# First normalisation of the first stage: scaling on ScalarE, gamma on GpSimd, VectorE adds the residual rows

**Profiler page.** One profiled execution on the slowest core, in us unless ns is written; L12 is line 12 of the kernel. 1 busy time (PEld: TensorE's weight loads), 2 busy tenths in 40 slices (PEclk: granted clock), 3 DMA queues, 4 the chain that ended last, 5 costly groups with the idle time before them and its releaser, 6 DMA issues.

```text
span 856.7 us, 12643 instructions
## 1 busy us (share of the span) xinstructions
PE 833.5 (97%) x4670; PEld 498.6 (58%) x4670; DVE 562.6 (66%) x1149; ACT 423.0 (49%) x574; POOL 562.2 (66%) x366
## 2 busy tenths in 40 slices
PE   8998999999999999999999999999999999999994
PEld 4654655555556555555555555554578898885441
DVE  4798857667657678667677666675776845335553
ACT  3254466556545666544666553666374323423432
POOL 0354299999996999996999996999201063333444
PEclk9999999999999999999999999999999999999997
DMA  8212400100000300000200000105099011574320
GB/s 269 81 49 93 133 23 26 50 1 26 26 1 26 100 1 26 26 1 27 78 22 26 26 2 26 52 24 197 7 291 342 6 56 44 172 272 135 117 77 19
DMA packets 61309, 63.77 MB, mean 74 GB/s; under 512 B 4024, under 2 KB 51904, under 8 KB 61248
## 3 DMA queue, kind: packets, MB, share of 16 engines
q1 hardware_dynamic: 55008, 54.81, 20.3%
q0 software_dynamic: 2688, 6.31, 2.0%
q10 hardware_dynamic: 3552, 1.84, 0.7%
HBM read 44.83 MB, written 19.16 MB: 75 GB/s over the span
## 4 chain that ended last, share of the span: by engine, by line
PE 89%; DVE 7%; issue 1%; ACT 1%; POOL 1%; POOLq 0%; DVEq 0%
PE st L877 22%; PE av L914 22%; PE mx L862 6%; PE bg L1525 5%; PE bu L1525 4%; PE bt L1534 4%; PE bgu L1814 3%; PE misc L836 3%; PE misc L931 2%; PE bank_a L399 2%; PE bank_a L424 2%; PE bgu L1811 1%; PE br L1534 1%; PE misc L946 1%; PE mx L946 1%; PE by L1814 1%
## 5 line engine op out<-in xcount | busy, mean ns | idle before, releaser
L666 POOL TENSOR_TENSOR accG<-accG,probs 128x1024 f32<-128x1024 f32 (+1 forms) x170 | 404.3, 2378 | 27.2 <-ACT probs L688 10.7
L688 ACT ACTIVATE probs<-st 128x1024 f32<-128x1024 f32 (+1 forms) x208 | 212.7, 1026 | 131.3 <-PE st L877 126.7
L741 DVE TENSOR_REDUCE mxp<-mx 128x1 f32<-128x512 f32 x285 | 186.0, 684 | 9.6 <-PE mx L862 8.6
L914 PE MATMUL av<-probs,V 128*64 128x512 f32 (+1 forms) x832 | 189.1, 597 | 0.8 <-ACT probs L688 0.8
L862 PE MATMUL mx<-K_hi,Q_hi 64*128 64x512 f32 (+1 forms) x405 | 131.5, 367 | 0.0
L914 PEld LDWEIGHTS av<-probs,V 128*64 128x64 f32 (+1 forms) x832 | 57.8, 136 | 111.3 <-issue 94.0
L877 PE MATMUL st<-Q_hi,K_hi 64*128 64x512 f32 (+1 forms) x416 | 117.0, 453 | 1.3 <-ACT probs L688 1.3
L877 PE MATMUL st<-Q_lo,K_hi 64*128 64x512 f32 (+1 forms) x416 | 111.8, 399 | 0.0
L877 PE MATMUL st<-Q_hi,K_lo 64*128 64x512 f32 (+1 forms) x416 | 108.3, 392 | 0.0
L862 PEld LDWEIGHTS mx<-K_hi,Q_hi 64*128 64x128 f32 x405 | 66.4, 185 | 27.1 <-issue 12.2
L877 PE MATMUL st<-M,ones_r 64*128 64x512 f32 (+1 forms) x288 | 81.0, 396 | 0.0
(11 more groups left out here) (266 smaller groups left out, 1413.6 us busy)
## 6 DMA issues: line engine op xcount, KB each, us to landing
seed<-scratch_maxima SPq DMA_DIRECT2D x16, 512.0 KB, 3.8
w_gate_up<-in_gate_up SPq DMA_DIRECT2D x4, 2048.0 KB, 11.6
w_down<-in_down SPq DMA_DIRECT2D x2, 2048.0 KB, 9.1
scratch_sorted_x<-zero SPq DMA_DIRECT2D x6, 514.0 KB, 7.1
xs<-scratch_sorted_x SPq DMA_DIRECT2D x24, 128.5 KB, 2.6
scratch_base<-zero SPq DMA_DIRECT2D x6, 512.0 KB, 9.9
base<-scratch_base SPq DMA_DIRECT2D x24, 128.0 KB, 2.1
xring<-in_x SPq DMA_DIRECT2D x4, 512.0 KB, 8.8
```

The costliest lines, as they stand in the source:

```text
L666: pool.tensor_tensor(total[0:r], so_far[0:r], probs[0:r, place(S, t)], ALU.add).then_inc(g_add, 1)
L688: act.activation(probs[0:r, place(S, t)], st[g % 2][0:r, :], ACT.Exp, scale=DH ** -0.5).then_inc(a_probs, 1)
L741: dve.tensor_reduce(mxp[:, F % 2, h * QT + i, j:j + 1], bank[:, 0:kn], AX.X, ALU.max).then_inc(v_mx, 1)
L914: mm = pe.matmul(av[h * DH:(h + 1) * DH, :], V[0:r, t, (2 * p + h) * DH:(2 * p + h + 1) * DH], probs[0:r, place(S, t), h * QC:(h + 1) * QC ...
```

**Starting point.**

| what | value |
|---|---|
| median of 3 runs | 858.43 us |
| profiled execution | 858.52 us |
| span of its profile | 856.7 us |
| TensorE matmul busy | 833.5 us (97%) |
| VectorE busy | 562.6 us (66%) |
| ScalarE busy | 423.0 us (49%) |
| GpSimd busy | 562.2 us (66%) |

**Reference program.**

```python
h = einsum('bsd,ed->bse', x, W_in) + b_in
decay = exp(-softplus(log_A))
s = s * decay + B_p * h_t ; y_t = C_p * s           # scan over the 2048 rows
out = einsum('bse,fe->bsf', y, W_out) + b_out
attn = (out - mean(out)) * rsqrt(var(out) + eps) * gamma + beta
x = layernorm(x + attn)
x = layernorm(x + cross_attention(x, ctx))          # 8 heads of 64
x = layernorm(x + ffn(x))                           # shared part and 16 experts, top 1
```

**Patch.** The scaling `(z - mean) * rstd` of a tile becomes one ScalarE activation (`normalised`), with a bias -mean * rstd that GpSimd prepares with the reciprocal deviation (`first_shift`). GpSimd multiplies the tile by gamma (`scaled`). VectorE only adds the residual rows and takes the second statistics. The second statistics, shifts, second normalisation, transposes, query and maximum pieces of a tile all move one slot later in the list. GpSimd's steps are listed in a new order, and one load of the input shares a semaphore with another.

```diff
+        shift1 = sb("shift1", [P, TILES])
...
+        QUERY_AT = 17
...
-        def slots(out=None, key=None, val=None, norm_b=None, shifts=None, norm_c=None, tr=None, query=None, piece=None,
+        def slots(out=None, key=None, val=None, norm_b=None, shifts=None, norm_c=None, tr=None, scale=None, query=None, piece=None,
                   low=None):
 
 
@@ -124,22 +126,23 @@
             pieces = iter(range(PIECES))
             for t in range(len(kv) + 4):
                 do(out, t, TILES)
-                if t == 16:
+                if t == QUERY_AT:
                     do(query, 0, 1)
-                do(norm_b, t - 5, TILES)
-                if t % 4 == 1:
-                    do(shifts, (t - 9) // 4, G)
-                do(norm_c, t - 10, TILES)
-                do(tr, t - 12, TILES)
-                if t > 16:
+                do(norm_b, t - 6, TILES)
+                if t % 4 == 2:
+                    do(shifts, (t - 10) // 4, G)
+                do(norm_c, t - 11, TILES)
+                do(tr, t - 13, TILES)
+                if t > QUERY_AT:
                     do(piece, next(pieces, -1), PIECES)
                 if t < len(kv):
                     kind, u = kv[t]
                     do(key if kind == "k" else val, u, 16)
-                if t > 16:
+                if t > QUERY_AT:
                     do(piece, next(pieces, -1), PIECES)
                 if t < len(kv) and kv[t][0] == "k":
                     do(low, kv[t][1], 16)
+                do(scale, t - 4, TILES)
                 if t >= THREE_FROM:
...
                 pool.wait_ge(d_xring[g % 2], 16 * (g // 2 + 1))
                 for t in range(4):
-                    ins = pool.tensor_tensor(xring[:, g % 2, t], xring[:, g % 2, t], rows[:, 2, :], ALU.add)
-                    ins.then_inc(g_xb, 1)
+                    pool.tensor_tensor(xring[:, g % 2, t], xring[:, g % 2, t], rows[:, 2, :], ALU.add)
...
+            def first_shift(g):
+
+                tiles = slice(4 * g, 4 * g + 4)
+                pool.wait_ge(v_mv1, 4 * (g + 1))
+                link(pool.tensor_scalar(ve[:, 0, tiles], mv[:, 0, tiles, 1], EPS, None, ALU.add))
+                link(pool.tensor_scalar(shift1[:, tiles], mv[:, 0, tiles, 0], -1.0, None, ALU.mult))
+                link(pool.tensor_tensor(rstd[:, 0, tiles], ve[:, 0, tiles], mhalf[:], ALU.pow))
+                pool.tensor_tensor(shift1[:, tiles], shift1[:, tiles], rstd[:, 0, tiles], ALU.mult).then_inc(g_rstd1, 1)
+
+            def scaled(half):
+
+                for t in range(2 * half, 2 * half + 2):
+                    pool.wait_ge(a_y, t + 1)
+                    pool.tensor_tensor(z[:, t], z[:, t], rows[:, 1, :], ALU.mult).then_inc(g_y, 1)
 
             def x1b(g):
 
@@ -229,19 +246,18 @@
                     ins = pool.tensor_tensor(z[:, t, :], z[:, t, :], rows[:, 3, :], ALU.add)
                 ins.then_inc(g_x1b, 1)
 
-            def first(g):
-                inverse(0, g, v_mv1, g_rstd1)
-
             def second(g):
                 inverse(1, g, v_mv2, g_rstd2)
 
 
-            for step, g in ((xb, 0), (xb, 1), (first, 0), (first, 1), (second, 0), (xb, 2), (first, 2), (second, 1),
-                            (xb, 3), (first, 3), (x1b, 0), (second, 2), (x1b, 1), (second, 3), (x1b, 2), (x1b, 3)):
+            for step, g in ((xb, 0), (xb, 1), (first_shift, 0), (scaled, 0), (scaled, 1), (first_shift, 1), (scaled, 2),
+                            (second, 0), (scaled, 3), (xb, 2), (first_shift, 2), (scaled, 4), (second, 1), (scaled, 5),
+                            (xb, 3), (first_shift, 3), (scaled, 6), (second, 2), (scaled, 7), (x1b, 0), (second, 3),
+                            (x1b, 1), (x1b, 2), (x1b, 3)):
                 step(g)
...
+            def normalised(t):
+
+                if t % 4 == 0:
+                    act.wait_ge(g_rstd1, t // 4 + 1)
+                act.activation(z[:, t], z[:, t], ACT.Identity, bias=shift1[:, t:t + 1], scale=rstd[:, 0, t:t + 1]
+                               ).then_inc(a_y, 1)
+
...
-            slots(key=key_high, val=value, norm_c=norm_c, tr=transposed, query=query_high)
+            slots(key=key_high, val=value, scale=normalised, norm_c=norm_c, tr=transposed, query=query_high)
...
             def norm_b(t):
 
-                if t % 4 == 0:
-                    dve.wait_ge(g_rstd1, t // 4 + 1)
-                dve.wait_ge(g_xb, t + 1)
-                link(dve.scalar_tensor_tensor(z[:, t], z[:, t], mv[:, 0, t, 0:1], rows[:, 1, :], ALU.subtract, ALU.mult))
-                dve.scalar_tensor_tensor(z[:, t], z[:, t], rstd[:, 0, t:t + 1], xring[:, (t // 4) % 2, t % 4],
-                                         ALU.mult, ALU.add).then_inc(v_b, 1)
+                dve.wait_ge(g_y, t + 1)
+                dve.tensor_tensor(z[:, t], z[:, t], xring[:, (t // 4) % 2, t % 4], ALU.add).then_inc(v_b, 1)
                 dve.wait_ge(v_b, t + 1)
                 link(dve.bn_stats(stats[:, t % 4, 1, :], z[:, t]))
                 dve.bn_aggr(mv[:, 1, t], stats[:, t % 4, 1, :]).then_inc(v_mv2, 1)
```

More of the change, by code:

```diff
@@ L80, in before_attention @@
         d_win, d_rows = sem("d_win"), sem("d_rows")
-        d_x0, d_cols = sem("d_x0"), sem("d_cols")
+        d_cols = sem("d_cols")
         d_ident = sem("d_ident")
@@ L92, in before_attention @@
         v_mv1, v_mv2 = sem("v_mv1"), sem("v_mv2")
-        g_const, g_link, g_xb, g_rstd1, g_rstd2 = sem("g_const"), sem("g_link"), sem("g_xb"), sem("g_rstd1"), sem("g_rstd2")
+        g_const, g_link, g_rstd1, g_rstd2 = sem("g_const"), sem("g_link"), sem("g_rstd1"), sem("g_rstd2")
         v_b = sem("v_b")
@@ L97, in before_attention @@
         p_t, a_t = sem("p_t"), sem("a_t")
-        g_x1b = sem("g_x1b")
+        g_x1b, g_y, a_y = sem("g_x1b"), sem("g_y"), sem("a_y")
         v_shift2, a_x1 = sem("v_shift2"), sem("a_x1")
@@ L230, in x1b @@
                 ins.then_inc(g_x1b, 1)
-            def first(g):
-                inverse(0, g, v_mv1, g_rstd1)
             def second(g):
                 inverse(1, g, v_mv2, g_rstd2)
-            for step, g in ((xb, 0), (xb, 1), (first, 0), (first, 1), (second, 0), (xb, 2), (first, 2), (second, 1),
-                            (xb, 3), (first, 3), (x1b, 0), (second, 2), (x1b, 1), (second, 3), (x1b, 2), (x1b, 3)):
+            for step, g in ((xb, 0), (xb, 1), (first_shift, 0), (scaled, 0), (scaled, 1), (first_shift, 1), (scaled, 2),
+                            (second, 0), (scaled, 3), (xb, 2), (first_shift, 2), (scaled, 4), (second, 1), (scaled, 5),
+                            (xb, 3), (first_shift, 3), (scaled, 6), (second, 2), (scaled, 7), (x1b, 0), (second, 3),
+                            (x1b, 1), (x1b, 2), (x1b, 3)):
                 step(g)
         def scalar_part(act):
-            act.dma_start(xT[:, 0, 0:512], io["xT"].rearrange("(k p) n -> p k n", p=P)[:, 0, 0:512]).then_inc(d_x0, 16)
+            act.dma_start(xT[:, 0, 0:512], io["xT"].rearrange("(k p) n -> p k n", p=P)[:, 0, 0:512]).then_inc(d_win, 16)
             act.dma_start(cols[:], io["cols"]).then_inc(d_cols, 16)
@@ L394, in tensor_part @@
                     if n == 0 and k == 0:
-                        pe.wait_ge(d_win, 16)
-                        pe.wait_ge(d_x0, 16)
+                        pe.wait_ge(d_win, 32)
                     else:
```

**Effect.**

| kernel | median | range |
|---|---|---|
| before | 858.44 us | 857.59 to 858.68 |
| after | 864.63 us | 863.90 to 865.20 |

A forecast was written before the change was run, and what follows sets the result against it. TensorE was taken to bound the first stage. Gains of 2.2 (stop), 1 (small stops) and 1 (clock), less 1 (later slots) and 0.2 (late factors), gave 3.0 us: 855.4 us, range 852.5 to 858.8.

The forecast's parts named there:

- What bounds the stage: First stage, about 20 to 101 us: TensorE sets the pace, busy 74.56 of 81 us, so 6.4 us idle can be won.
- VectorE's load as the gain: First stage: VectorE sheds 0.67 us a tile, 10.8 us over 16 tiles, and catches up before the query.
- the 2.16 us stop ahead of a maximum piece: TensorE's stop behind a VectorE maximum: it goes, a gain of 2.2 us.
- small ones: Small TensorE stops in the first stage: about 1 us of them goes.
- The price of the addition: VectorE's one added addition per tile: taken at 412 ns, as the one that reads PSUM takes.
- The wait of ScalarE for the last factors: Factors of the last four tiles, after GpSimd's last residual rows, ahead of ScalarE's query copies: a cost of 0.2 us.
- the way to a slower kernel: Late rows hold ScalarE 3 us or more before the query, first stop 5 us, about 860 us; slower had chance 0.14.
- The later slots: End of the first stage: two more maximum pieces fall behind the last key product, costing 1 us.
- The clock: First stage, granted clock 0.82 for 9.5 us, about 1.7 us of full-speed work: perhaps 1 us comes back.

**Why the prediction was wrong.**

The prediction was 855.4 us, 3 us faster; the kernel after takes 864.63 us, 6.2 us slower. The main cause: ScalarE's new scaling of tiles 8 and 12 waits 4.11 and 4.51 us for factors that GpSimd makes only after two blocks of four beta additions, 2.97 us each, and ScalarE's key and query copies stand behind that wait. With these eight additions left out the kernel took 859.22 us against 858.54 before. With the factors merely put ahead of them it took 861.32 us, so the order alone is worth 3.3 of the 6.2 us.

**What bounds the stage: right.** TensorE sets the pace. The stage became 5.31 us longer: 3.45 us of idle TensorE, and 1.86 us of longer busy time.

**VectorE's load as the gain: wrong, and this is where the expected 3 us went.** The prediction said that the stops came from VectorE running late, so that with less work on it the 2.16 us stop ahead of a maximum piece and about 1 us of small ones would go. VectorE did get free: its busy time in the stage fell from 67.80 to 60.59 us. The 2.16 us stop fell to 0.28 us, but behind a longer stop of 3.99 us, and TensorE did not gain. In the run without the late beta additions, where ScalarE's long waits are gone, this stop is 2.36 us, with VectorE idle for 2.15 us right before: the maximum stands in VectorE's program behind the shift of the second normalisation, and the shift waits for a reciprocal of GpSimd, which stands behind a gamma multiplication. With gamma put on VectorE instead, and so with more load on it, the longest stop ahead of a maximum piece is 0.85 us (TensorE ran at half clock from 69 to 72 us there, which also gives VectorE time). In the kernel before, the same chain was already there, GpSimd's reciprocal first and VectorE's shift second:

```profile
68.16 1.04 POOL L221 TENSOR_TENSOR rstd<-ve,mhalf 128x4 f32<-128x4 f32 x1
...
69.74 0.13 DVE L363 SCALAR_TENSOR_TENSOR shift<-mv,rstd 128x4 f32<-128x4 f32 x1
```

VectorE was busy without a gap there, but the reciprocal ended only at 69.20 us, so at this step its load delayed the shift by 0.54 us at most. How much of the reciprocal's own lateness was VectorE's (GpSimd had waited 1.65 and 0.18 us for its statistics a little earlier) no run separates. The row that named VectorE as releaser told whose instruction came last, not that its load was the reason. As for what the relief was worth: the kernel before with only the later slots, all work on its old engines, took 859.39 us and reached the first score product at 101.62 us; with the work moved and the eight additions left out it took 859.22 us and reached it at 100.58 us. That is 1.0 us of the stage but 0.2 us of the median, within the spread of the runs, and 6 us of GpSimd's work had been left out for it.

**The price of the addition: nearly right.** It was taken at 412 ns and measures 484 ns in the mean (the group L374 below), so VectorE saves 16 x (515 + 572 - 484) ns = 9.6 us instead of 10.8. The busy time of the stage fell by 7.2 us; the four shifts of the second normalisation alone rose from 0.6 to 1.7 us. The groups of the new passes in the kernel after, 0 to 105 us (busy, mean ns, idle before and its releaser):

```profile
L239 POOL TENSOR_TENSOR xT<-xT,x 128x256 f32<-128x256 f32 x16 | 11.7, 729 | 22.0 <-ACT xT L301 22.0
...
L301 ACT ACTIVATE xT<-xT,shift,rstd 128x256 f32<-128x256 f32 x16 | 9.5, 592 | 9.6 <-POOL shift L233 9.6
...
L374 DVE TENSOR_TENSOR xT<-xT,xring 128x256 f32<-128x256 f32 x16 | 7.8, 484 | 0.0
```

The idle columns tell more than the durations: GpSimd waits 22.0 us for ScalarE, and ScalarE 9.6 us for GpSimd. The two now wait for each other. The new work on GpSimd is not slowed by what runs beside it: the gamma multiplications take 0.73 us in the mean, and a block of four beta additions takes 2.97 us where it took 3.14 and 3.25 us before.

**The wait of ScalarE for the last factors: the right mechanism, priced at 0.2 us.** This is the term that turned the sum round: it measures 4.11 and 4.51 us of waiting. The prediction named it as the way to a slower kernel, with one hold of 3 us or more, a first stop of 5 us and 860 us; the stop is 3.99 us, and the time is 4.6 us over even that. Two things were missed. The hold comes at both late groups, tiles 8 and 12, not only at the last. And the beta additions do not keep their old time: in the kernel before GpSimd began the third block at 47.12 us, as soon as its rows had landed. Now it begins at 52.46 us, behind the gamma multiplication of tile 7, which waits for ScalarE; the load was issued 2.1 us later than before (45.18 against 43.10 us), which would put the start at about 49.2 us, an estimate, and leaves 3.3 us to the new place in the list. The list of GpSimd had slack as long as it waited for data alone, and lost it when each multiplication tied it to ScalarE's pace. With gamma on VectorE, which cuts that tie, the block begins at 48.98 us and the kernel took 860.50 us, although VectorE has 16 passes more. The Trainium skill, PSUM — Partial Sum Buffer, section "Engine vs sequencer instructions", says that the queues of ScalarE, VectorE and GpSimd are strictly first in, first out. The trace agrees: the statistics of tile 11 were ready at 50.15 us, and GpSimd read them at 55.40 us, behind the gamma multiplication of tile 7 and the additions.

**The later slots: 1 us was right only for the old division.** Alone, on the kernel before, they cost 0.9 us (859.39 against 858.51 us). With the work moved they save: going back to the old slots took the kernel after from 864.63 to 867.83 us, and with the factors put first from 861.32 to 864.24 us. The tile's chain passes two more hand-overs between engines; that this is why it needs the slot is read from the waits, not shown by a run of its own.

**The clock: expected back by 1 us, it cost more.** The prediction put the clock's price before at 1.7 us from the whole 9.5 us of a window at 0.82; on the 7.31 us that TensorE was busy there it is 1.3 us. In the kernel after, from 72 to 78 us, behind the 3.99 us stop, TensorE is at exactly half clock, its 1.2 GHz level. The window of the kernel after:

```profile
72.00:78.00 6.00, 4.49 (x11) 2.67 (x11) 3.32 (x10) 4.26 (x10) 2.00 (x3) 0.50 0.15 45
```

4.49 us of matmuls at half clock are 2.2 us lost, an estimate. In the kernel before the clock fell as well, to 0.85 with 1.59 us busy from 69 to 72 us and to 0.58 with 3.00 us busy from 72 to 75 us, which is 1.5 us lost in the same way. So the clock accounts for roughly 0.7 of the 1.86 us of longer busy time; the rest is not traced. Without the late beta additions it stays at 1.00 from 60 to 82 us, and so it does with the later slots alone on the kernel before. Part of the 5.4 us that leaving the additions out gives back is therefore clock, and the 0.9 us that the later slots cost is a net of it: they lose more than that elsewhere. Which stops bring the clock down stays open. The run with the additions left out has stops of 1.32 and 2.36 us and keeps 1.00; the one with the factors put first has stops of 1.32 and 2.37 us ahead of the same instructions, one of 1.45 us some microseconds before them, and falls to 0.53 from 75 to 78 us.

**What stays open.** The run with the eight additions left out also takes 6 us of work from GpSimd, so it does not part the order of its list from its load. The swap of the order alone, 3.3 us, is what the order is shown to be worth; it moves the additions ahead of the second reciprocals, where they cost again (a wait of 2.56 us of ScalarE), so a better place for them might give back more. No run has both the factors first and gamma on VectorE. The 0.7 us behind the stage has no cause shown. The maxima are stored closer behind the load of x (0.94 us instead of 1.93 us), but with the later slots alone they are 0.96 us behind it and nothing is lost there; with the moved work and the old slots nothing is lost either (the second seed load 31.70 us behind the first score product, as before). Only the two together lose it.

**What to carry to other kernels.**

Before you move a pass to another engine, follow the in-order list of each engine that it touches: a new wait stands ahead of everything that comes later in the list, and a step that first waited only for a load now waits for its neighbour's pace. Put the small instructions that others wait for (factors, reciprocals) ahead of bulk work whose result is needed later; here that alone was worth 3.3 us. Look also at what the bulk work then stands ahead of. A row that names an engine as releaser does not say that the engine is overloaded: ask what its instruction was itself waiting for before you count its load as the gain.

**What the runs showed of the hardware that I had not expected.**

The power of 128x4 values on GpSimd takes 1.04 us, more than the 0.73 us of a whole 128x256 multiplication on the same engine. Four short instructions for one group of factors take 2 us.

VectorE's addition of two SBUF tiles takes 0.39 us, and up to 0.97 us when GpSimd adds at the same time. The timeline of VectorE in the kernel after, the slow one beside GpSimd's block at 52.46 us:

```profile
50.06 0.39 DVE L374 TENSOR_TENSOR xT<-xT,xring 128x256 f32<-128x256 f32 x1
...
52.49 0.97 DVE L374 TENSOR_TENSOR xT<-xT,xring 128x256 f32<-128x256 f32 x1
```

The Trainium skill, GPSIMD Engine Reference, section "Key points", says that GpSimd shares its SBUF interfaces with VectorE and contends with VectorE instructions that have two SBUF inputs. The trace agrees in this pair of rows. Most of the 16 additions are not touched (the median is 0.39 us); together they take 7.8 us, about 1.5 us more than at 0.39 us each, on an engine with 8 us of idle time between 60 and 82 us. In the kernel before, VectorE's two fused passes had been stretched too, to 0.91 and 0.83 us beside a block of GpSimd's additions, against 0.50 and 0.48 us right behind it.
